# Counting edges by 25 ranges of 50 destinations, with the source's one-hots made in bulk

**Trace summary.** One profiled execution on the slowest core, in us unless ns is written; L12 is line 12 of the kernel. 1 busy time (PEld: TensorE's weight loads), 2 busy tenths in 40 slices (PEclk: granted clock), 3 DMA queues, 4 the chain that ended last, 5 costly groups with the idle time before them and its releaser, 6 DMA issues. The chain is left out here.

```text
span 3218.5 us, 33562 instructions
## 1 busy us (share of the span) xinstructions
PE 2814.7 (87%) x10948; PEld 1849.2 (57%) x10949; DVE 1732.6 (54%) x3011; ACT 782.6 (24%) x1372; POOL 94.7 (3%) x104
## 2 busy tenths in 40 slices
PE   6887699978788866899999979699999999895998
PEld 4555476654334344555677755466666666553665
DVE  6887477852999962810156465444354354264222
ACT  0112211100556631110011114323333333310211
POOL 0000000000000000000000000200000000000232
PEclk9999699989999977999999989799999999996999
DMA  2000212232122101100010001300000000167642
GB/s 52 0 0 26 84 45 71 61 85 63 52 63 55 47 8 26 43 1 0 24 31 16 28 0 35 115 15 19 18 10 20 18 11 5 46 173 245 160 81 48
DMA packets 96041, 152.98 MB, mean 48 GB/s; under 512 B 18891, under 2 KB 70323, under 8 KB 95317
## 3 DMA queue, kind: packets, MB, share of 16 engines
q1 hardware_dynamic: 89897, 133.40, 14.3%
q0 software_dynamic: 6048, 18.31, 2.7%
HBM read 121.80 MB, written 32.63 MB: 48 GB/s over the span
## 5 line engine op out<-in xcount | busy, mean ns | idle before, releaser
L916 PE MATMUL bank<-gat_ring,ft_one 125*128 125x418 f32 x720 | 279.6, 530 | 63.8 <-DVE gat_ring L866 63.8
L1877 PE MATMUL bank<-att_prob,att_v 125*128 125x418 f32 x720 | 306.0, 514 | 6.7 <-ACT att_raw L1928 6.7
L1978 DVE TENSOR_REDUCE att_top<-bank 125x1 f32<-125x418 f32 x360 | 201.3, 589 | 134.8 <-PE bank L1848 133.0
L916 PEld LDWEIGHTS bank<-gat_ring,ft_one 125*128 125x128 f32 x720 | 130.7, 191 | 210.8 <-DVE gat_ring L866 105.8
L1920 ACT ACTIVATE att_prob<-bank 125x418 f32<-125x418 f32 x360 | 160.6, 522 | 367.7 <-PE bank L1866 367.4
L260 PE MATMUL bank<-y_mem,hot_dst 125*125 x1125 | 215.9, 345 | 35.9 <-DVE y_mem L208 33.1
L260 PEld LDWEIGHTS bank<-y_mem,hot_dst 125*125 x1125 | 153.8, 137 | 97.1 <-issue 56.5
L208 DVE TENSOR_SCALAR y_mem<-node_ids,edge_cols 125x1250 f16 x375 | 203.8, 543 | 0.0
L1101 DVE CUSTOM_DVE_ANT_0 counts_T<-a_wide,no_edge 125x1250 bf16<-125x1250 f32 x120 | 174.9, 1458 | 31.6 <-DVE pair_max L1101 14.6
L829 ACT ACTIVATE gat_ring<-gat_ring,a_cols 125x1250 f32<-125x1250 f32 x120 | 159.3, 1335 | 126.1 <-DVE gat_ring L861 125.3
L861 DVE SCALAR_TENSOR_TENSOR gat_ring<-v_wide,a_shift,u_wide 125x1250 f32<-125x1250 f32 x120 | 180.4, 1505 | 9.2 <-DMA v_wide<-uv_rows_dram 9.2
(11 more groups left out here) (390 smaller groups left out, 3958.7 us busy)
## 6 DMA issues: line engine op xcount, KB each, us to landing
moe_w<-in_L_ffn_w_dram SPq DMA_DIRECT2D x16, 1152.0 KB, 13.5
counts_T<-in_L_mix_w_qkv_dram SPq DMA_DIRECT2D x18, 384.0 KB, 4.5
mix_w<-in_L_mix_W_qkv_dram SPq DMA_DIRECT2D x18, 384.0 KB, 3.4
att_w<-in_L_ffn_qkv_w_dram SPq DMA_DIRECT2D x18, 384.0 KB, 4.2
a_wide<-a_rows_dram SPq DMA_DIRECT2D x12, 546.9 KB
u_wide<-uv_rows_dram SPq DMA_DIRECT2D x12, 546.9 KB
v_wide<-uv_rows_dram SPq DMA_DIRECT2D x12, 546.9 KB
counts_dram<-counts_T SPq DMA_DIRECT2D x1, 5468.8 KB
```

What stands on the lines that cost most here:

```text
L916: op = pe.matmul(ps[3 * h + n][:, 0:w], ft_one[:, h, j], ring[:, i % SLOTS, c0:c0 + w], start=(j == 0), stop=(j == NT - 1))
L1877: op = pe.matmul(ps[n][:, 0:wd], v[r % 2][:, j, h:h + 2], prob[:, i % 2, c0:c0 + wd], start=(j == 0), stop=(j == NT - 1))
L1978: dve.tensor_reduce(top[:, t, n:n + 1], bank[0:TT, 0:wd], AX_X, ALU.max).then_inc(side_free, 1)
```

**Starting point.**

| what | before |
|---|---|
| median of 3 runs | 3216.16 us |
| profiled execution, its own time | 3220.55 us |
| its span | 3218.5 us |
| TensorE (PE) busy | 2814.7 us, 87% |
| VectorE (DVE) busy | 1732.6 us, 54% |
| ScalarE (ACT) busy | 782.6 us, 24% |
| stretch 100 to 200 us: PE busy, DVE busy, granted clock | 81.08 us, 81.45 us, 1.00 |
| stretch 300 to 340 us: PE busy, DVE busy, granted clock | 24.08 us, 26.17 us, 0.72 |

**Computes.**

```python
src = jnp.concatenate([_s, _d, _loop])          # 20000 + 20000 + 1250 edges
dst = jnp.concatenate([_d, _s, _loop])
_o = jnp.argsort(dst, stable=True)
src = src[_o]
dst = dst[_o]
...
xn = _layernorm(x, axis=-1)
x = x + _L0_gnn_ref(xn, ..., src, dst) + _L0_mix_ref(xn[None], ...)[0]
...
# in the graph stages: e = leaky_relu(a1[src] + a2[dst]); softmax over each dst; segment_sum(alpha * ft[src], dst)
```

**Change tried.** The counts are made directly in their turned form, with the source's place within its block (0 to 124) on the output's partitions and the pair (block of the source, destination within a range of 50) on 500 columns, so one bank holds one range. The one-hots of the source's place are made for all edges ahead of the loop, in five bulk compares (`hot_low`). A pass then makes only the pair's one-hots (500 wide) for the 5 groups and does 5 matmuls of 500 columns; there are 25 ranges instead of 10 blocks and three slots instead of two. The three loop values of a range are packed into one integer, loaded as one register and taken apart in registers. The loops over the ranges are unrolled. The mask is made from transposes of the kept counts after every fifth range. `hot_low` lies on the memory of `x`, so `x` is loaded in `ln0`, tile by tile, and the counts are stored from `ln0` behind those loads.

```diff
+    WIN, EVEN, PER = 50, TT + 1, 5
+    NW = N // WIN
-        SLOTS = 2
+        SLOTS = 3
+        hot_pair = g.sb(c, "hot_pair", [TT, SLOTS, EG, NT * WIN], BF16)
+        hot_low = nc.alloc_sbuf_tensor_at("hot_low", [TT, ES, EG, EVEN], BF16, offset=spare)
...
-                for p0, p1 in SPRAY:
-                    sp.dma_start(g.x_rows[p0:p1, :, :], x.rearrange("(t p) f -> p t f", p=TT)[p0:p1]).then_inc(x_loaded, 16)
-                sp.wait_ge(kept, NT + 1)
-                for p0, p1 in SPRAY:
-                    sp.dma_start(g.counts_dram[p0:p1], g.counts_T[p0:p1, :, :]).then_inc(g.spilled, 16)
-                sp.wait_ge(x_loaded, 32)
...
+                for n in range(2):
+                    dve.tensor_scalar(loop_up[:, n:n + 1], loop_i[:, n:n + 1], 14 - 7 * n, None, ALU.logical_shift_left).then_inc(cnt, 1)
...
+                dve.tensor_tensor(loop_one[:, 1:2], loop_one[:, 0:1], loop_i[:, 2:3], ALU.bitwise_or).then_inc(vec, 1)
...
+                low_all = hot_low[:, :, :, :].rearrange("p r g n -> p (r g) n")
+                for r0 in range(0, EG * ES, ES):
+                    dve.tensor_tensor(low_all[:, r0:r0 + ES].rearrange("p r (a b) -> p r a b", b=2),
+                                      low_twice[:, r0:r0 + ES].unsqueeze(2).broadcast_to([TT, ES, EVEN // 2, 2]),
+                                      low_ids16[:, :].rearrange("p (a b) -> p a b", b=2).unsqueeze(1).broadcast_to([TT, ES, EVEN // 2, 2]),
+                                      ALU.is_equal).then_inc(low_hot, 1)
                 dve.wait_ge(ranged, 16)
                 dve.sem_inc(used, SLOTS)
-                with dve.Fori(0, NT) as b:
-                    lo = dve.value_load(loop_row[0:1, bass.ds(b * 3, 1)], min_val=0, max_val=ES * NT - 1)
-                    hi = dve.value_load(loop_row[0:1, bass.ds(b * 3 + 1, 1)], min_val=1, max_val=ES * NT)
-                    shift = dve.value_load(loop_row[0:1, bass.ds(b * 3 + 2, 1)], min_val=-ES * NT, max_val=ES)
+                for b in range(NW):
+                    packed = dve.value_load(loop_row[0:1, b:b + 1], min_val=0, max_val=2 ** 25)
+                    lo = nc.s_assert_within(dve.snap(packed // 16384), 0, ES * NW - 1)
+                    hi = nc.s_assert_within(dve.snap(lo + packed // 128 % 128), 1, ES * NW)
+                    shift = dve.snap(packed % 128 - lo)
                     with dve.Fori(lo, hi) as i:
...
                         for e in range(EG):
-                            dve.tensor_scalar(hot_dst[:, bass.ds(slot, 1), e].squeeze(1), node_ids16[:, bass.ds(b * TT, TT)],
-                                              edge_cols[:, 1, e, bass.ds(t, 1)], None, ALU.is_equal)
-                            op = dve.tensor_scalar(hot_src[:, bass.ds(slot, 1), e].squeeze(1), node_ids16[:, :],
-                                                   edge_cols[:, 0, e, bass.ds(t, 1)], None, ALU.is_equal)
+                            op = dve.tensor_scalar(hot_pair[:, bass.ds(slot, 1), e].squeeze(1), pair_ids16[:, :],
+                                                   edge_key[:, e, bass.ds(t, 1)], -1024.0 * b, ALU.subtract, ALU.is_equal)
...
+                        act.activation(g.counts_T[:, :, (o * PER + k) * WIN:(o * PER + k + 1) * WIN],
+                                       ps[k][0:TT, 0:NT * WIN].rearrange("p (j d) -> p j d", j=NT), ACT.Copy).then_inc(kept, 1)
...
+                for o in range(NW // PER):
+                    for k in range(PER):
+                        packed = pe.value_load(loop_row[0:1, o * PER + k:o * PER + k + 1], min_val=0, max_val=2 ** 25)
...
+                        with pe.Fori(lo, hi) as i:
...
+                            for e in range(EG):
+                                op = pe.matmul(ps[k][0:TT, 0:NT * WIN], hot_low[:, bass.ds(t, 1), e, 0:TT].squeeze(1),
+                                               hot_pair[:, bass.ds(slot, 1), e].squeeze(1),
                                                start=False, stop=False, skip_group_check=True)
...
+                    pe.wait_ge(kept, o * PER + 2 * PER)
+                    for k in range(2):
+                        pe.wait_ge(masked_s, o * 2 + k + 1)
+                        for j in range(NT):
+                            op = pe.transpose(ps[5 + j // 4][0:TT, (j % 4) * TT:(j % 4 + 1) * TT],
+                                              g.counts_T[:, j, (o * 2 + k) * TT:(o * 2 + k + 1) * TT], g.ident[0:TT, 0:TT])
...
+                if spill is not None:
+                    for p0, p1 in SPRAY:
+                        sp.dma_start(spill[0][p0:p1], spill[1][p0:p1]).then_inc(spill[2], 16)
...
-        stage_rows(nc, g, "ln0", g.x_rows, dst_T=g.y_T)
+        stage_rows(nc, g, "ln0", g.x_rows, dst_T=g.y_T, parked=((g.x_rows, x.rearrange("(t p) f -> p t f", p=TT)),),
+                   spill=(g.counts_dram, g.counts_T, g.spilled))
```

More of the change, by code:

```diff
@@ L66, with stage_adjacency @@
 SPRAY = ((0, 112), (112, TT))
-def stage_adjacency(nc, g, src, dst, x):
+def stage_adjacency(nc, g, src, dst, spare):
     g.new_stage()
+    WIN, EVEN, PER = 50, TT + 1, 5
+    NW = N // WIN
+    ROUND = 1.5 * 2.0 ** 23
     with ExitStack() as c:
@@ L81, in stage_adjacency @@
         edge_cols = g.sb(c, "edge_cols", [TT, 2, EG, ES], F32)
-        node_ids = g.sb(c, "node_ids", [TT, N], I32)
-        node_ids16 = g.sb(c, "node_ids16", [TT, N], F16)
-        tile_range = g.sb(c, "tile_range", [ES, 2], F32)
[L85 to L95, removed]
-        zeros = g.sb(c, "zeros", [TT, TT], BF16)
-        SLOTS = 2
-        hot_dst = g.sb(c, "hot_dst", [TT, SLOTS, EG, TT], BF16)
-        hot_src = g.y_T[:, :, :].rearrange("p k n -> p (k n)")[0:TT, 0:SLOTS * EG * N // 2].bitcast(BF16).rearrange(
-            "p (s e n) -> p s e n", s=SLOTS, e=EG)
@@ L102, in stage_adjacency @@
-        staged = g.sb(c, "staged", [TT, N], F32)
+        low_ids = g.sb(c, "low_ids", [TT, EVEN], I32)
+        low_ids16 = g.sb(c, "low_ids16", [TT, EVEN], F16)
+        pair_ids = g.sb(c, "pair_ids", [TT, NT * WIN], I32)
+        pair_ids16 = g.sb(c, "pair_ids16", [TT, NT * WIN], F16)
+        scaled = nc.alloc_sbuf_tensor_at("adj_scaled", [TT, 2, EG * ES], F32, offset=spare + 83168 + 0)
+        raised = nc.alloc_sbuf_tensor_at("adj_raised", [TT, 2, EG * ES], F32, offset=spare + 83168 + 2656)
@@ new lines, in stage_adjacency @@
+        floor = nc.alloc_sbuf_tensor_at("adj_floor", [TT, 2, EG * ES], F32, offset=spare + 83168 + 5312)
+        edge_key = g.sb(c, "edge_key", [TT, EG, ES], F32)
+        edge_low = g.sb(c, "edge_low", [TT, EG * ES], F32)
+        low_twice = g.sb(c, "low_twice", [TT, EG * ES, 2], F16)
+        tile_range = g.sb(c, "tile_range", [ES, 2], F32)
+        range_rows = g.sb(c, "range_rows", [NW, 2, ES], F32)
+        tile_ids = g.sb(c, "tile_ids", [NW, 2, ES], I32)
+        tile_idf = g.sb(c, "tile_idf", [NW, 2, ES], F32)
@@ new lines, in stage_adjacency @@
+        block_lo_i = g.sb(c, "block_lo_i", [NW, 2], I32)
+        block_lo = g.sb(c, "block_lo", [NW, 2], F32)
+        touches = g.sb(c, "touches", [NW, ES], F32)
+        first_last = g.sb(c, "first_last", [NW, 6], F32)
+        before = g.sb(c, "before", [NW, NW], F32)
+        loop_f = g.sb(c, "loop_f", [NW, 3], F32)
+        loop_i = g.sb(c, "loop_i", [NW, 3], I32)
+        loop_up = g.sb(c, "loop_up", [NW, 2], I32)
+        loop_one = g.sb(c, "loop_one", [NW, 2], I32)
+        loop_row = g.sb(c, "loop_row", [1, NW], I32)
@@ L113, in stage_adjacency @@
         counted = g.sem("adj_counted")
-        staged_s = g.sem("adj_staged")
+        split = g.sem("adj_split")
+        low_hot = g.sem("adj_low_onehots")
         turned_t = g.sem("adj_counts_turned")
@@ L117, in stage_adjacency @@
         masked_s = g.sem("adj_masked")
-        x_loaded = g.sem("adj_x_loaded")
         ps = g.psum
@@ L126, in _ @@
                 sp.wait_ge(vec, 12)
-                sp.dma_start(loop_row[0:1, :], loop_i[:, :]).then_inc(ranged, 16)
-                for p0, p1 in SPRAY:
-                    sp.dma_start(g.x_rows[p0:p1, :, :], x.rearrange("(t p) f -> p t f", p=TT)[p0:p1]).then_inc(x_loaded, 16)
-                sp.wait_ge(kept, NT + 1)
-                for p0, p1 in SPRAY:
-                    sp.dma_start(g.counts_dram[p0:p1], g.counts_T[p0:p1, :, :]).then_inc(g.spilled, 16)
-                sp.wait_ge(x_loaded, 32)
+                sp.dma_start(loop_row[0:1, :], loop_one[:, 1:2]).then_inc(ranged, 16)
             @block.gpsimd
             def _(pool):
-                pool.iota(node_ids[:, :], pattern=[[1, N]], base=0, channel_multiplier=0).then_inc(made, 1)
                 pool.iota(tile_ids[:, 0], pattern=[[1, ES]], base=1, channel_multiplier=0).then_inc(made, 1)
                 pool.iota(tile_ids[:, 1], pattern=[[-1, ES]], base=ES, channel_multiplier=0).then_inc(made, 1)
-                pool.iota(block_lo_i[:, 0:1], pattern=[[0, 1]], base=0, channel_multiplier=TT).then_inc(made, 1)
```

(119 more changed lines are left out.)

**After the run.** Change in run time: -1.5%.

After the change the kernel takes 3166.56 us (median of 4 runs, 3163.53 to 3169.49) against 3216.39 us before (4 runs), a ratio of 0.9847 with a 95% interval of 0.9836 to 0.9859: 49.8 us less.

What follows compares the result with a forecast made beforehand. VectorE's compares were to bound the counting: 17.5 + 23 bulk + 130 passes + 38 switches + 10 transposes + 8 tail = 227 us, 90 us sooner; less 4 and 5 us given back, about 80 us less, 3138 us, range 3105 to 3172.

Steps and rivals of the forecast that it cites:

- the stage: The edge counting before the first batch-norm of ln0 at 317.25 us; forecast to end near 227 us, 90 us sooner.
- The source's one-hots in bulk: Ahead of the counting loop: 41,580 elements of one-hots at an assumed doubled 16-bit rate, 23 us, starting near 17.5 us.
- the range chain's store: Before the counting loop: this store and the register loads were to hide behind the bulk one-hots, starting near 17.5 us.
- VectorE was to set the pace: Counting loop: five compares, 1.35 us, make VectorE pace about 90 passes at about 1.45 us, 130 us in all.
- a loop gap of 0.3 us on TensorE: Counting loop: TensorE's idle time per pass, some 0.3 us, beside about 1.15 us of matmul columns.
- A switch of range: Between ranges of the counting: 1.6 us on VectorE with one register load instead of three, 24 switches, 38 us.
- The transposes: In the counting: TensorE's transposes, done five times over, were to cost about 10 us.
- the tail: The last term of the counting's forecast time, about 8 us.
- `ln0` was to wait: Start of ln0: x no longer loads during the counting, so about 4 us of waiting for its first tile.
- Storing the counts later: After the counting: the spill of the counts runs into the next stage's small loads, about 5 us.
- The worst case: Counting: loop and register work not hidden, 90 passes at 2.2 us, 25 switches at 4 us, slow bulk; about 3265 us.
- the slow rate: Bulk one-hots at the float32 tensor-tensor rate, 1250 elements in 1458 ns: 45 us instead of 23 us, total 3160 us.

**Why the forecast was right in sign and held in its range, and where it missed.**

The kernel went from 3216.39 to 3166.56 us, 49.8 us less; forecast were about 80 us less, 3138 us, with a range of 3105 to 3172 us. The sign and the range held, the latter near its upper end. But "faster", a gain of 2% or more, had been given 94 chances in 100 and "same" only 2, and the gain was 1.5%. That was much too sure: a gain of 2% is reached at 3152 us, and the range went up to 3172 us. The main cause of the gain is the smaller amount of one-hots and matmul columns in the counting of the edges, which ended 53.3 us sooner: 90 passes of 5 matmuls of 500 columns in place of 75 passes of 15 of 416 or 418, and 450 compares of 500 elements plus a bulk of 22.1 us in place of 375 pairs of 125 and 1250. About half of it comes from making the source's one-hots in bulk: with them put back into the passes the kernel took 3190.23 us, 23.7 us more (some 7 us of it, by an estimate, went with a lower granted clock: 0.82 in the stage against 0.96). That kernel was still 27.1 us faster than the one before the change; there VectorE set the pace at 2.43 us a pass, where before the passes came 3.3 us apart. How much of these 27.1 us is due to the narrower compares, the fewer matmul columns, the third slot, the unrolled loops, the single register load or the moved loads of `x` was not separated: with three registers loaded instead of one the kernel took 6.6 us more, and the others were not run. The main cause of the shortfall is TensorE's handling of its own loops: with TensorE's loops alone written out with constants the kernel took 3136.34 us, 30.2 us less, though its matmuls were the same.

- The source's one-hots in bulk were to cost 23 us and start near 17.5 us, with the range chain's store hidden behind them. Right: 22.1 us from 17.25 us. The first pass started at 41.97 us, 1 us later than the forecast's 40.5 us. The rate was inferred from a float32 operation of 1250 elements in 1458 ns, doubled for 16 bits by assumption; 8,316 elements took 4483 ns, 1.85 a nanosecond against 0.86.
- VectorE was to set the pace at about 1.45 us a pass, with a loop gap of 0.3 us on TensorE. This is the step that failed. The 0.3 us had no row behind it: between the passes of before TensorE stood idle 0.23 us, and that was put down to a wait for VectorE. By the forecast's own terms TensorE needed 1.15 + 0.3 = 1.45 us as well, so the question of who sets the pace was open. TensorE set the pace, at 1.83 us: 1.24 us of matmuls and a gap of 0.58 us, twice the estimate. VectorE's own pass was 1.69 us, not 1.45: the compares took the forecast time (1.39 us) but 0.30 us of loop work stood between them, of which the passes of before showed nothing (there ten pairs of compares, two passes' worth, followed each other without a gap, 3.09 us for five). Over 90 passes 0.38 us are 34 us. With TensorE's loops alone written out with constants the passes came 1.69 us apart, and TensorE waited for VectorE. With VectorE's alone the kernel took 3163.45 us, no clear difference, and with both engines' 3087.62 us, 78.9 us less. The Trainium skill, "Advanced Engine Details and Errata", section "Control Flow Timing", puts a compare-and-branch at about 108 ns; the 0.58 us here holds one, beside register arithmetic and a wait; no run here timed the branch alone.
- A switch of range was to cost 1.6 us on VectorE, 38 us for 24 of them. On TensorE, which mattered, a switch took 3.17 us from pass to pass, 1.34 us more than a plain step; 20 of them are 27 us, 11 us less than forecast (the other four are in the next step). With three registers loaded at a switch instead of the packed one the kernel took 3173.14 us, 6.6 us more.
- The transposes, five times over, were to cost 10 us. They cost 4 x (7.47 - 1.83) = 23 us between passes, since the second ten wait for ScalarE to empty the banks of the first ten; the fifth time is in the tail. 13 us missed.
- The tail was to cost 8 us. Right: 255.60 to 263.65 us.
- `ln0` was to wait 4 us for the first tile of `x`. Right: 3.4 us. Storing the counts later was to cost the next stage's loads 5 us: it did not. `ln0` and the hand-over took 30.91 us instead of 29.98 us, and the small loads behind them landed no later after their issue (from the last issue to the first use 301.28 to 302.76 us, against 350.27 to 351.80 us before).
- The worst case, 90 passes at 2.2 us, 25 switches at 4 us and the bulk at the slow rate, was put at 3265 us. With the other terms as they were its sum is 17.5 + 45 + 198 + 100 + 10 + 8 = 378.5 us for the stage and, with the 9 us given back, about 3287 us.

The stage was forecast to end at 227 us and ended at 263.65 us: 1 + 34 - 11 + 13 = 37 us of misses. The giving-back was 4.3 us instead of 9. That the total stayed inside the range is in part luck: the switches and the giving-back came out some 16 us cheaper than forecast, for no reason that the forecast gave. At their forecast size the time would have been about 3182 us, outside the range.

**What to carry to other kernels.**

When a change shortens the work of a loop pass, take the register work of each engine from a pass in which that engine is not busy enough to hide it, add it to each engine's pass, and only then ask who sets the pace; here TensorE's idle time between passes was 0.23 us beside 15 matmuls of 2.85 us before, and 0.58 us beside 5 matmuls of 1.24 us after, a third of the pass. Why the gap was larger after the change was not isolated. If both engines carry such work, removing it from one uncovers the other's, so the gains of single edits (30 us, and 3 us at most) say little about both (79 us). Work made in bulk ahead of a loop pays when it lifts the pacing engine out of the way, and it is priced by the pace that remains, not by its own busy time.

**What the runs showed of the hardware that was not expected.**

The releaser named in a trace (the work said to have ended a wait) can be a coincidence. At a range switch the trace names ScalarE's copy as what TensorE waited for, 0.15 us after that copy's end (55.82 + 0.59 = 56.41, TensorE at 56.56); but in the first five ranges TensorE's wait for ScalarE is met from the start, as `kept` begins at 5. With three register loads instead of one, TensorE began 0.78 us after the copy's end (56.26, 57.04), which points to the register loads and not to the copy.

Registers cost in two places: two more loads of a register from memory, without the unpacking, lengthened TensorE's idle time at a switch by 0.63 us, while loading the shift instead of computing it went with passes shorter by 0.09 us on TensorE (gap 0.49 us for 0.58) and by 0.11 us on VectorE (0.19 us for 0.30).

In the kernel after the change, after 28.8 us without work, TensorE's first 15 matmuls of 500 columns took 5.98 us, 0.40 us each, though the granted clock that the profile gives for 42 to 46.5 us is 1.00. With both engines' loops written out the first 15 took 5.95 us, and the next 20 took 4.39 us, 0.22 us each.
